# A four-layer transformer kernel: the first expert's rows gathered by TensorE instead of by DMA, one one-hot fewer ahead, and 26 zero products more

**Trace summary.** The page is one execution under the profiler, slowest core; times in us unless marked ns, Lnnn a source line. Parts: engine busy times, 40 slices in busy tenths (PEclk is TensorE's granted clock), DMA queues, the critical chain, the costliest instruction groups (busy, mean ns, idle before and its releaser), DMA issues.

```text
span 290.3 us, 7715 instructions
## 1 busy us (share of the span) xinstructions
PE 251.6 (87%) x3294; PEld 141.9 (49%) x3304; DVE 219.5 (76%) x436; ACT 169.2 (58%) x279; POOL 66.5 (23%) x76
## 2 busy tenths in 40 slices
PE   8986898986798787899999999999999985869991
PEld 3432643332243233454735657575675741338991
DVE  0698889949678478987479788878888887779933
ACT  1696375597567754788667858577573465004510
POOL 8077330009201720000000000000008010066730
PEclk9999999999579999999999999999999999999998
DMA  7998000000000000000016000000000020001255
GB/s 253 437 425 295 7 3 0 3 0 2 0 2 0 2 0 3 0 2 2 2 32 269 3 11 2 14 0 13 11 3 12 11 82 3 1 23 34 37 101 145
DMA packets 9954, 16.31 MB, mean 56 GB/s; under 512 B 1344, under 2 KB 8512, under 8 KB 9280
## 3 DMA queue, kind: packets, MB, share of 16 engines
q1 hardware_dynamic: 8256, 14.36, 13.4%
q0 software_dynamic: 976, 0.85, 1.8%
q10 hardware_dynamic: 688, 0.60, 0.7%
HBM read 13.39 MB, written 2.42 MB: 54 GB/s over the span
## 4 chain that ended last, share of the span: by engine, by line
PE 49%; DVE 26%; ACT 10%; DMA 6%; issue 6%; POOL 1%; SPq 1%; POOLq 0%; DVEq 0%; ACTq 0%
PE PS L713 5%; PE PS L660 5%; PE PS L648 4%; PE PS L633 4%; PE PS L687 3%; PE PS L669 3%; PE PS L703 3%; DMA out<-WK,IDX 3%; PE PS L585 3%; DMA W<-in_w 2%; DVE PTB L1722 2%; DVE AR L1757 2%; PE PS L578 2%; PE PS L418 2%; DVE EX L1369 1%
## 5 line engine op out<-in xcount | busy, mean ns | idle before, releaser
L341 POOL TENSOR_TENSOR AR<-WK,CO 128x1024 f32<-128x1024 f32 x16 | 32.0, 2015 | 46.7 <-DVE WK L1430 25.6
L418 PE MATMUL PS<-IDLE 128*128 128x512 bf16 x138 | 36.3, 394 | 2.2 <-POOL EPSC L320 1.3
L368 POOL MEMSET AR<- 128x8 bf16 x8 | 1.0, 124 | 115.4 <-ACT AR L1113 115.4
L1113 ACT ACTIVATE AR<-PS,V 128x512 f32<-128x512 f32 x32 | 22.7, 770 | 3.9 <-PE PS L669 3.9
L1480 DVE TENSOR_TENSOR AR<-PS,ST 128x1024 f32<-128x1024 f32 x16 | 19.4, 1222 | 6.3 <-ACT ST L978 6.3
L418 PEld LDWEIGHTS PS<-IDLE 128*128 128x128 bf16 x148 | 13.4, 100 | 15.5 <-issue 4.3
L669 PE MATMUL PS<-CO,AR 128*128 128x128 f32 x128 | 17.1, 277 | 0.9 <-DVE AR L1480 0.9
L486 PE MATMUL PS<-AR,QT 64*32 64x256 f32 x256 | 11.5, 417 | 7.1 <-DVE EX L1369 5.2
L660 PE MATMUL PS<-W3S,WK 128*128 128x512 f32 x32 | 17.3, 628 | 0.0
L669 PEld LDWEIGHTS PS<-CO,AR 128*128 128x128 f32 x128 | 14.1, 141 | 6.7 <-DVE AR L1480 6.3
L713 PE MATMUL PS<-OA,W3S 128*128 128x128 f32 x128 | 16.2, 279 | 1.2 <-issue 1.2
(11 more groups left out here) (300 smaller groups left out, 581.8 us busy)
## 6 DMA issues: line engine op xcount, KB each, us to landing
W3S<-in_w SPq DMA_DIRECT2D x1, 2180.0 KB, 17.5
W<-in_w SPq DMA_DIRECT2D x1, 2048.0 KB, 10.4
FC<-in_wm SPq DMA_DIRECT2D x1, 2048.0 KB, 18.8
W<-in_wm SPq DMA_DIRECT2D x1, 2048.0 KB, 7.8
W<-in_w SPq DMA_DIRECT2D x1, 1152.0 KB, 8.8
XA<-in_xT SPq DMA_DIRECT2D x2, 256.0 KB, 4.0
B<-in_b2s SPq DMA_DIRECT2D x1, 512.0 KB, 18.3
odd_sum<-IDLE SPq DMA_DIRECT2D x4, 128.0 KB, 17.5
```

What stands on the lines that cost most here:

```text
L341: nc.gpsimd.tensor_tensor(KBD[:, n % 2, :, :], SQ[:, c:c + P].unsqueeze(1).broadcast_to([P, HR, P]), hmask.unsqueeze(2).broadcast_to([P, H ...
L418: mm(bank(b_), IDLE[:, 0:P], IDLE[:, :], start=True, stop=True)
L1113: A(QK3[:, t % 2, s, 4 * k:4 * k + 4, :].rearrange("p c n -> p (c n)"), bank((k3_bank(t) if s else q3_bank(t)) + k), ACT.Identity, bias=vc ...
```

**Old kernel.**

| what | value |
|---|---|
| time, median of 3 runs (lowest to highest) | 291.48 us (290.04 to 291.55) |
| time of the profiled execution | 292.07 us |
| its span | 290.3 us |
| mean granted clock of PE | 0.979 |
| busy: PE, DVE, ACT, POOL | 87%, 76%, 58%, 23% of the span |
| chain that ended last: PE, DVE, ACT, DMA, issue | 49%, 26%, 10%, 6%, 6% |
| granted clock, in 40 slices | 9999999999579999999999999999999999999998 |

**Computes.**

```python
# L1
y = jnp.einsum('btd,bdr->btr', x, a1)
y = jnp.einsum('btr,bdr->btd', y, bb1)
y = jax.nn.gelu(y, approximate=False)
y = jnp.einsum('btd,bdr->btr', y, a2)
y = jnp.einsum('btr,bdr->btd', y, bb2)
...
# L3, experts: each takes its 128 best tokens
gate = jax.nn.softmax(tok @ Wgate.T, axis=-1)
k_cap = bs // E                          # 1024 // 8
vals, idx = jax.lax.top_k(gate.T, k_cap)
idx_flat = idx.T.reshape(-1)
w = vals.T
g = _ln(tok[idx_flat], mlp_g, mlp_b).reshape(k_cap, E, d)
y = jnp.einsum('ked,ehd->keh', g, fc1s) + b1s
y = jax.nn.gelu(y, approximate=True)
y = jnp.einsum('keh,edh->ked', y, fc2s) + b2s
y = y * w[..., None]
tok = tok.at[idx_flat].add(y.reshape(-1, d))
```

**Change tried.** It has three parts. (1) Expert 0's rows are no longer gathered by DMA: ScalarE widens its one-hot from bf16 to fp32 into HS (`FIRST`), and PE multiplies the normalized rows in SBUF (XN) with it, eight fp32 products of 128x128x128 that are summed in PSUM where the transpose wrote before (`first_rows`). (2) AHEAD goes from 5 to 4: DVE builds four one-hots before expert 0 instead of five, PE runs `slot_rows` for experts 0, 1 and 2 ahead of expert 0 instead of 0 to 3, the zero products between them become one string of four behind `slot_rows(0)`, and POOL's order is now fetch 1 to 4, and then an `add_rows` and a `fetch` in turn. (3) Zero products are added in L1 and L2: one more, eight and five around `scores(8)` to `scores(10)`, five more before `scores(12)`, and seven before `queries(0)`.

```diff
--- before.py
+++ after.py
@@ -43,7 +43,7 @@
 DIG = 8
 NCAND = P // E
 RW = 5
-AHEAD = 5
+AHEAD = 4
 ED = 5
 LEAD = 2
 
@@ -193,6 +193,7 @@
         EARLY, LAST = slice(0, NT - 1), slice(NT - 1, NT)
         GRID = 2.0 ** 60
         ODD = HS[:, 0:HALF]
+        FIRST = HS.rearrange("p (t n) -> p t n", t=NT)
 
         OUT = XB[:, :]
         OUT2 = OUT.rearrange("p (t d) -> p t d", t=NT)
@@ -399,14 +400,13 @@
                                      compute_op=ALU.add).then_inc(sem(f"added{e % 2}"), 16)
 
             pool.wait_ge(sem("xn_stored"), 32)
-            for e in range(AHEAD + 1):
+            for e in range(1, AHEAD + 1):
                 fetch(e)
-            add_rows(0)
-            fetch(AHEAD + 1)
-            add_rows(1)
-            fetch(AHEAD + 2)
-            for e in range(2, ED):
+            for e in range(ED):
                 add_rows(e)
+                if AHEAD + 1 + e < E:
+                    fetch(AHEAD + 1 + e)
+
 
 
         @block.tensor
@@ -763,13 +763,15 @@
             tail0(0, 9)
             tail0(1, 2)
             pe.wait_ge(sem("normed"), 7)
-            keep_busy(9, 6)
+            keep_busy(10, 6)
             tail0(1, 3)
+            keep_busy(8, 6)
             scores(8)
             tail0(1, 4)
             scores(9)
             tail0(1, 5)
             tail0(1, 6)
+            keep_busy(5, 6)
             scores(10)
             weighted_values(8)
             scores(11)
@@ -784,7 +786,7 @@
             keep_busy(7, 6)
             tail2(0, 1)
             pe.wait_ge(sem("normed"), 11)
-            keep_busy(8, 6)
+            keep_busy(13, 6)
             scores(12)
             tail2(0, 2)
             tail2(0, 3)
@@ -797,6 +799,7 @@
             scores(15)
             weighted_values(13)
             weighted_values(14)
+            keep_busy(7, 3)
             queries(0)
             keys(0)
             weighted_values(15)
@@ -911,6 +914,13 @@
                     pe.wait_ge(sem("xg"), e)
                 pe.transpose(PS[:, 2, 0:P], XR[:, e, :], ident).then_inc(sem("xgt"), 1)
 
+            def first_rows():
+                pe.wait_ge(sem("xn"), NT)
+                pe.wait_ge(sem("first"), 1)
+                for t in range(NT):
+                    m = mm(PS[:, 2, 0:P], XN[:, t, :], FIRST[:, t, :], start=(t == 0), stop=(t == NT - 1))
+                m.then_inc(sem("xgt"), 1)
+
             def expert1(e):
                 pe.wait_ge(sem("xg"), e + 1)
                 if e >= 2:
@@ -942,10 +952,11 @@
                     if t % 4 == 3:
                         m.then_inc(sem("scattered"), 1)
 
-            for e in range(AHEAD - 1):
+            slot_rows(0)
+            keep_busy(4, 7)
+            first_rows()
+            for e in range(1, AHEAD - 1):
                 slot_rows(e)
-                keep_busy(3, 7)
-            turn_rows(0)
             for s in range(E + 2):
                 if s < E:
                     expert1(s)
@@ -1277,6 +1288,8 @@
                   scale=vcol("l3_mg")).then_inc(sem("xg"), 1)
 
             nc.scalar.preload_act_table_set("gelu_apprx_tanh_and_others")
+            act.wait_ge(sem("onehot"), 1)
+            A(FIRST, OHB[:, :, 0, :], ACT.Identity).then_inc(sem("first"), 1)
             expert_in(0)
             for e in range(E):
                 if e + 1 < E:
```

**Effect.** The kernel now needs 2.9% more time.

| | before | after |
|---|---|---|
| time, median of 3 runs (lowest to highest) | 291.48 us (290.04 to 291.55) | 297.88 us (295.75 to 300.07) |
| ratio of after to before, 95% interval | | 1.0294 (1.0218 to 1.0370) |
| span and granted clock of the profiled execution | 290.3 us, 0.979 | 298.2 us, 0.981 |

The kernel became slower by 6.4 us by the medians. The two profiled executions differ by 7.9 us at practically the same mean clock. Executions more than 1.5% above the fastest of their kernel are left out of every ratio here, and the profiled execution of the kernel before, 292.07 us, was itself slower than each of its three timed ones.

A forecast was written before the change was run, and what follows sets the result against it. Layer 1's low clock and the experts' start, set by PE, DVE and POOL, with POOL's scatter chain ending the program, were taken to matter: 291.5 - 1.7 (zero products) - 1.4 (experts) = 288.4 us, 8 in 10 between 286.0 and 290.8.

The forecast's parts named there:

- Expert 0 starts 2.7 us earlier: Expert start: without the DMA gather and with one one-hot fewer ahead, first products start near 257.5 instead of 260.16 us.
- Expert 1 gains about 1.4 us in spite of its gather, and POOL's first scatter as much: Expert stretch: expert 1 still waits for its gather, issued at 257.14 us; it, the first scatter and the end gain 1.4 us.
- One one-hot more between later experts delays only experts 3 to 7, which have slack: Later experts: the extra one-hot between them delays only experts 3 to 7, whose slack absorbs it; no loss in the sum.
- The gather by products gives expert 0 an early start, and the end gains with it: Expert stretch: dropping expert 0's DMA gather helps it start 2.7 us earlier; the program's end gains about 1.4 us.
- a net gain of 1.7 us: Zero products around layer 1: keeping the clock up gives 1.5 to 2 us, entered in the sum as 1.7 us.
- Eight mostly fill a wait, five delay the scores by 1.1 us, and the low clock from 73 to 83 us goes away: Layer 1: eight zero products take 1.89 us, mostly in PE's wait; five delay scores 1.1 us; gain 1.5 to 2 us.
- the long dip: Layer 1 products, clock at 0.50 between 76 and 80 us: its whole price on the chain estimated at 3.0 us.
- The other added products fall into waits, at no cost: The zero products added beyond the eight and five: taken to fall into waits, at no cost.
- The other side named in the prediction: Clock falls later anyway, zero products cost 2 us, expert 1 gains nothing: 293 us; slower by over 0.5% given 0.07.

**Why the prediction was wrong.**

I had forecast 288.4 us, faster by 1%; the kernel took 297.88 us, slower by 2.9% (2.2 to 3.7). Two things cost about as much as each other: POOL's later gathers, which came with the shorter lead of the experts, and the 26 zero products. Each alone, added to the kernel before, made it slower by 3.3 and 3.8 us at equal mean clock (distance from a line through the executions of the kernel before, time against mean granted clock; an estimate), and both together by 6.4 us.

**The main cause in the experts is the lead of four one-hots instead of five, and in it the place of the gathers for experts 6 and 7 in POOL's queue.** With the zero products taken out and four one-hots kept, the kernel took 1.0135 of the time before (0.9999 to 1.0271); with five one-hots instead, and what that constant moves, POOL's order too, 1.0022 (0.9965 to 1.0079). The intervals of the two overlap; at equal clock the executions don't (3.0 to 3.5 us slower, and -0.6 to 0.7), and the stretch in the traces says the same. From the first one-hot to the end, the three kernels that have four one-hots ahead and POOL's changed order took 41.1 to 42.2 us, the four with five one-hots 37.1 to 38.7 us. With four, PE waited for the gathered rows of experts 1, 6 and 7 for 1.82, 2.07 and 1.63 us; with five, 0.47 us in all. The first of these waits cost nothing as long as the clock stayed up, as expert 1's products started 9.7 us after the first one-hot with four and 9.8 with five; expert 7's started at 27.8 and 23.2 us.

- *Expert 0 starts 2.7 us earlier.* Right: 2.4 us earlier, counted from the first one-hot.
- *Expert 1 gains about 1.4 us in spite of its gather, and POOL's first scatter as much.* Wrong. I had left the issue of this gather where it was. It moved back by 1.0 us, counted from the first one-hot: its row numbers come from products that now stand behind the gather by products on PE, and as POOL's first gather it starts 0.9 us after them instead of 0.3. In the changed kernel it is issued 0.5 us after expert 0's products start, and its rows were there 4.1 us after the issue; PE waited 2.80 us, and the expert's products then ran 2.08 us instead of 1.16 because the clock had fallen (granted 0.59 from 266 to 270 us). Expert 1's products started 0.5 us later than before, counted from the first one-hot, and the first scatter 2.0 us later. In the kernel with the expert part alone, where the clock stayed up, they started 0.5 us and 0.4 us earlier: also then not 1.4 us. The page "TensorE: Matmul & The Clock Gate" of the Trainium skill (Part 1) says that the clock falls when the engine has idled and is released by activity; the trace agrees here, as the fall came behind the 2.80 us wait. It also fell behind waits of 3.02 and 1.75 us at the same place in two other kernels, and stayed up behind one of 1.82 us.
- *One one-hot more between later experts delays only experts 3 to 7, which have slack.* This is the step of the sum that failed most. The slack was in the gathers, not in the one-hots: one expert less of lead, and POOL's new order, in which the gathers for experts 6 and 7 stand behind one scatter more than before, of 1.6 to 2.7 us each, made the rows of experts 6 and 7 late. I had followed the chain that ended the kernel before (scatters, landings, loads) and taken it to stay the last one. Now PE's products for experts 5 to 7 end the kernel. With the two gathers each put one scatter earlier, and four one-hots kept, the waits of 2.07 and 1.63 us were gone and the stretch fell from 41.1 to 39.7 us, although its clock fell behind expert 1's wait, at a price of 1.5 us that the other profile did not pay. Without that fall the stretch would be that of five one-hots (about 38.2 us, an estimate, against 38.0 us).
- *The gather by products gives expert 0 an early start, and the end gains with it.* With five one-hots, where nothing else gets in the way, it gives nothing: expert 0 starts 1.0 us sooner, the first scatter starts 14.1 us after the first one-hot (14.5 before), and the stretch takes 38.0 us (37.9 before). What ends the kernel is what follows on POOL and DMA.

**The zero products.** I had priced them at a net gain of 1.7 us. Added alone they made the kernel slower, 1.0167 (1.0064 to 1.0269). This term of the sum had the wrong sign.

- *Eight mostly fill a wait, five delay the scores by 1.1 us, and the low clock from 73 to 83 us goes away.* The delay was right. From the start of the L541 products to that of the L569 products behind them, kernels took 11.8 us with no low clock and no added full-length products (two kernels), 12.8 us with no low clock and the added products (the changed kernel), 13.1 us with a short low clock and no added full-length ones (two kernels), 14.2 and 13.9 us with a short low clock and the added ones (two kernels), and 14.3 us before, whose clock was at half for 10 us. So the five cost about 1 us every time, and the long dip, whose price I had put at 3.0 us, cost 2.5 us there (14.3 less 11.8). The gain is not theirs: the long low clock of the profile before was also absent from the four experiments without the full-length products, two of which had no low clock at all there (theirs stood near 30 to 42 us instead), while two of the three kernels that have them still had a short one. I took one execution's clock for a property of the kernel.
- *The other added products fall into waits, at no cost.* They did fall into waits: from the L572 products, just ahead of the thirteen that replace eight, to the L593 products behind the seven, both kernels take 59.16 us. But 26 more products are 26 more weight loads and 26 more matmuls in PE's stream, and with them PE stops at a fixed product near 158 us: after 116 of 128, in all four kernels with 26 products more (three with the real ones, one with tiny ones), for 1.97, 1.28, 0.65 and 1.83 us. No kernel without them stops there. In the changed kernel the clock fell behind the stop, and the stop and the slow products took 3.7 us together. Tiny products, which add hardly any PE time, bring the same stop (1.83 us), so it hangs on the stream's length; at equal clock they made the kernel 1.8 us slower. I had not thought of this at all.

The other side named in the prediction (293 us: the zero products cost 2 us, the first gather comes late) went the right way and named the first late gather, but neither the later gathers nor the stop.

**What the profiles add up to.** Of the 7.9 us between them, 1.3 us arise ahead of the first changed product, where only the clock differs; the L541 to L569 stretch gives back 1.5 us; the stop with its low clock costs 3.7 us; the expert stretch costs 4.3 us.

**Open.** The 26 zero products alone cost 4.9 us by the ratio (1.9 to 7.8) and 3.8 us at equal clock (2.9 to 4.3 over four executions). Tiny products with the same stop cost 0.5 us by the ratio (-0.9 to +1.8) and 1.8 us at equal clock (0.5 to 4.0), and the five products delay the scores by about 1 us. Together that is about 2.8 us; where the last us goes is not settled. How long the stop is depends on when one block of instructions is fetched (last section); what sets that moment is open. It wasn't the 2 MB load alone, for with the load moved away the stop still was 1.28 us.

**What to carry to other kernels.**

Before taking a stage of lead away, list for each later item when its transfer is issued and when it is used: a queue in program order, as POOL's with a scatter of 1.6 us or more in front of each gather, turns one stage less into waits at items that never waited before. An early start gained at the head of a pipeline is worth nothing if the chain that ends it starts at a later, unchanged point (2.4 us gained at expert 0, 4.3 us lost by the end). And take a stretch of low clock in a single profile for one draw: compare it in several executions before you pay for it with filler products.

**What the runs showed of the hardware.**

PE stopped at one fixed instruction for nothing that it waits for in the program, and 26 more products ahead of it, even tiny ones, brought the stop. The page of the changed kernel shows fetches of instructions as a queue of their own:

```profile
q8 instruction: 26, 0.43, 0.6%
```

These are 26 packets of 16.5 KB each (0.43 MB over 26), and all eight kernels have 26. The page "Runtime: NRT & Kernel Launch" of the Trainium skill, section "Instruction fetch mechanics", says that the sequencer streams instructions by DMA in blocks of 16 KiB, 256 instructions, and calls the cost of crossing a block's edge mostly hidden. The packet size agrees. At the fixed product after 116 of 128 the cost was not hidden: 0.65, 1.28, 1.83 and 1.97 us in the four kernels with 26 products more, and none in the four without. The product lies in a run of 128 matmuls and 128 weight loads that take 1.2 us, the densest stretch of instructions around it.

The traces also hold the time of each packet. In all four kernels with the stop, one packet of this queue falls near it, and PE goes on 1.4 to 1.6 us after the packet has arrived. In the changed kernel, the DMA view cut to 157.3 to 157.4 us shows it, with its share of the 16 engines:

```profile
q8 instruction: 1, 0.02, 54.9%
```

| kernel | packet begins | packet ends | first of the 128 products | PE goes on | stop |
|---|---|---|---|---|---|
| zero products alone | 157.56 | 158.44 | 158.19 | 160.03 | 0.65 |
| changed, 2 MB load moved | 155.32 | 156.61 | 155.55 | 158.02 | 1.28 |
| before, 26 tiny products | 155.94 | 156.82 | 155.20 | 158.22 | 1.83 |
| changed | 157.36 | 158.24 | 156.59 | 159.75 | 1.97 |

The later the packet begins, counted from the first of the 128 products, the longer the stop (from 0.63 us ahead of them to 0.77 us behind). In the kernel before, such a packet lasts from 157.62 to 158.50 us, and PE runs through the place without a stop. That PE waits for this block, and that the block's edge falls at this product, is inferred from these times, from the packet size and from the stop's coming with the longer stream; no row marks the edge or names the engine whose instructions the packet holds.
